# Interleaving prep and FFN steps into attention: every third key chunk instead of every second, without filler matmuls

## The chip, the cores and the metric

The kernel runs as one program on the eight cores of a Trainium2 chip. The time is that of one launch, in device microseconds, of the slowest core. Every core computes the output of half of one sequence; the cores do not exchange data.

## The reference

Input x has 4 sequences of 8192 tokens and 1024 features. Cut to what matters:

```python
xn = layernorm(x)                                   # no scale, no bias
q, k, v = split(xn @ w_qkv)                          # 16 heads of 64
q, k = rope(rmsnorm(q)), rope(rmsnorm(k))
s = softmax(q * 64**-0.5 @ k.T) @ v @ w_proj + b_proj
f = (silu(xn @ wg.T) * (xn @ wu.T)) @ wd.T           # hidden 3072, weights int / 127
out = x + s * silu(f)
```

Attention is not causal: 4096 queries of a core see all 8192 keys of the sequence.

## The kernel before

A core has NTOT = 8192 tokens for keys and values and NOWN = 4096 own ones for queries, FFN and output. The program is written as lists of instructions for each engine, in the order of emission; every engine runs its own list in order, and semaphores carry the dependences. So the order in which the Python code emits is the order of work on each engine. The DMA queue of SyncE (SP) is in order too.

The stages:

1. Weights are converted to bf16 and stored in DRAM (lines 278 to 315).
2. A layer norm phase over 16 token tiles of 512 (lines 675 to 759) stores xn to xn_scr. Behind each tile from the third on, the generator `gen_prep` is stepped 26 times.
3. Attention (lines 809 to 940): 8 pairs of heads, in each 8 query tiles of 512, in each NCH = 64 chunks of 128 keys. For a chunk TensorE makes two score matmuls side by side into one half of ps_s (two halves, so two chunks), ScalarE one exponential of 128x1024 at line 859, and TensorE two matmuls of the values into ps_pv and, in every second chunk, four for the sums into ps_z, for chunks two or three back. At the end of each chunk `pump()` is called: 8 x 8 x 64 = 4096 calls. At the end of a query tile VectorE works out the reciprocals of the sums (lines 886 to 912), and `flush`, emitted with the third chunk of the next tile (at the end of a pair: right away), has TensorE wait for them (zib) and broadcast them.
4. The output projection and the gating with the FFN result (lines 946 to 1007).

Two Python generators hold work that is emitted step by step, one step for each `next`:

- `prep_pairs` (line 321), for each of the 8 pairs: one step that loads weights; for each of 16 token tiles one that loads xn (into xnp, one buffer, which is free when the V projection of the tile before has read it, lines 356 and 494) and the RoPE tables; for K, and for own tiles (the first 8) for Q too, a job of four steps: eight projection matmuls, the matmul for the norm, the matmul that broadcasts it with RoPE on VectorE, and a second norm whose maximum bounds the scores; one step for the V projection and its store; and one at the end of a pair that makes its bias for the exponential, cbias, by way of two small DMAs. A step of a tile whose xn is not stored yet only yields.
- `ffn_units` (line 535), for each of 8 own tiles: one step of loading xn, for each of 24 blocks a load of weights, a gate projection and an up projection of eight matmuls each, and for each of 8 output blocks a load and a down projection of 24 matmuls. Its elementwise work runs on VectorE and ScalarE. It uses ps_b, prep uses ps_a.

Each pair of attention needs its K, Q and V from DRAM and its cbias. Ahead of a pair, the loop of lines 811 and 812 steps `gen_prep` until the pair is prepared, with nothing in between; then GpSimd issues three loads (line 814) that wait for the end of attention of the pair before as well. After the last pair whatever is left in the generators is emitted (line 942).

`pump` (line 775) steps, on calls 1, 5, 9, ..., prep, and on calls 3, 7, 11, ..., FFN; where one generator is at its end, the other. When both are, every call emits a filler, a 128x512 matmul of zeros into ps_a (`keepwarm`).

Of the kernel before, what the change touches and what calls it, by code (L numbers as in the profile page):

```python
# [66 lines left out]
def build_program(NTOT=8192, NOWN=4096, TT=512, QT=512):  # L67
# [35 lines left out]
    with ExitStack() as es:  # L103
        E = es.enter_context
        zeros = E(nc.sbuf_tensor("zeros", [128, 512], BF16))
# [113 lines left out]
        ps_a = E(nc.psum_tensor("ps_a", [128, 512], F32))  # L219
# [16 lines left out]
        def mm(out, lhsT, rhs, start, stop, tp=None, waits=(), inc=None):  # L236
            def f(e, o=out, l=lhsT, r=rhs, st=start, sp=stop, tp=tp):
                return e.matmul(o, l, r, start=st, stop=sp, tile_position=tp)  # L238
            return P.emit("pe", f, waits=waits, inc=inc)
# [4 lines left out]
        def ac(fn, waits=()):  # L244
            return P.emit("ac", fn, waits=waits, inc="ac")

        bank = {k: {"w": None, "r": None} for k in
                ("s0", "s1", "s2", "s3", "pv", "z", "a", "b")}
# [29 lines left out]
        for c in range(NC):  # L278
# [5 lines left out]
                waits=[el, ev_bst0[sl]])  # L284
            ev_stg[sl] = ec
            ev_bst0[sl] = dma("sy", "gbst%d" % sl, wqkv_scr[c], bst[sl][:, 0:3072],
                              waits=[ec])
# [12 lines left out]
        for i, (rows, src, dst) in enumerate(wlist):  # L300
# [6 lines left out]
                     waits=[ev_stg_free[slot], ev_wq_all])  # L307
            ec = dv(lambda e, it=it, bt=bt: e.tensor_copy(out=bt, in_=it),
                    waits=[el, ev_bst[slot]])
# [365 lines left out]
        for tt in range(NTT):  # L675
# [7 lines left out]
            for c in range(NC):  # L683
                ev_xf[sl] = dma("sy", "sxf%d" % sl, xf[sl][c][:, :],
                                x_fm[c * 128:(c + 1) * 128, t0:t0 + TT],
                                waits=wx if c == 0 else ())
            ev_xf_free[sl] = []
            evxb = None
            for c in range(NC):
# [5 lines left out]
                      waits=[evxb])  # L695
            evA = evB = None
            for c in range(NC):
# [16 lines left out]
                     waits=[em])  # L714
# [5 lines left out]
                     waits=[evB, em2])  # L720
# [10 lines left out]
                    waits=[ea])  # L731
            eba = mm(pa_[:, 0:TT], onesf[0:1, 0:128], a_row[:, :], True, True,
                     waits=[ea, bank[na_]["r"]], inc="pe")
            ebb = mm(pb_[:, 0:TT], onesf[0:1, 0:128], b_row[:, :], True, True,
                     waits=[eb, bank[nb_]["r"]], inc="pe")
# [4 lines left out]
            for c in range(NC):  # L740
# [4 lines left out]
                    waits=wts + ([ev_xn_rd] if (c == 0 and ev_xn_rd) else []))  # L745
# [17 lines left out]
            next(gen_prep)  # L763
        npump = [0]
        gens = [gen_prep, gen_ffn]
        gdone = [False]
        dfirst = [True]

        def keepwarm():
            w = [bank["a"]["r"]] if dfirst[0] else ()  # L770
            dfirst[0] = False
            mm(ps_a[:, 0:512], zeros[:, 0:128], zeros[:, 0:512], True, True,
               waits=w)

        def pump():
            npump[0] += 1
            if gdone[0]:
                keepwarm()
                return
            r = npump[0] % 4  # L780
            if r == 1:
                g, h = gens[0], gens[1]
            elif r == 3:
                g, h = gens[1], gens[0]
            else:
                return
            try:
                next(g)
            except StopIteration:
                try:  # L790
                    next(h)
                except StopIteration:
                    gdone[0] = True
                    keepwarm()
        ev_kvqf = None
        ev_pfree = [None, None, None]
        ev_ost_free = None
# [11 lines left out]
        for p in range(NP):  # L809
# [11 lines left out]
            for qt in range(NQT):  # L821
                q0 = qt * QT
                mm(ps_pv[:, 0:QT], zeros[:, 0:128], zeros[:, 0:QT], True, False,
                   waits=[ek, bank["pv"]["r"]])
# [24 lines left out]
                for c in range(NCH):  # L849
                    hf = c % 2  # L850
                    so = hf * 1024
                    mm(ps_s[:, so:so + QT], kb[sl][0:64, c * 128:(c + 1) * 128],
                       qb[sl][0:64, q0:q0 + QT], True, True, tp=(0, 0),
                       waits=[ek, ev_sexp[hf]])
                    ev_s = mm(ps_s[:, so + 512:so + 512 + QT],
                              kb[sl][64:128, c * 128:(c + 1) * 128],
                              qb[sl][64:128, q0:q0 + QT], True, True, tp=(64, 0),
                              inc="pe")
                    ev_exp[c] = ac(lambda e, c=c, so=so, p=p: e.activation(  # L859
                        out=pr6(c), in_=ps_s[:, so:so + 1024], func=AF.Exp,  # L860
                        bias=cbias[:, p:p + 1], scale=1.0),
                        waits=[ev_s] + pfree[c % 6])
                    pfree[c % 6] = []
                    ev_sexp[hf] = ev_exp[c]
                    if c == 2:
                        if pend_flush[0] is not None:
                            pend_flush[0]()
                            pend_flush[0] = None
                        mm(ps_z[:, 0:QT], zeros[:, 0:128], zeros[:, 0:QT], True,
                           False, waits=[bank["z"]["r"]])  # L870
                    if c >= 2:
                        emit_pv(c - 2)
                    if c >= 3 and c % 2 == 1:
                        emit_z(c - 3)
                    pump()
# [4 lines left out]
                          True, inc="pe")  # L880
                evc2 = mm(ps_z[:, 0:1], zeros[:, 0:128], zeros[:, 0:1], False,
                          True, inc="pe")
# [5 lines left out]
                         waits=[evc1, st["oraw_free"][osl]])  # L888
                bank["pv"]["r"] = eor
                ez0 = dv(lambda e: e.tensor_copy(out=zt[:, :], in_=ps_z[:, 0:QT]),  # L890
                         waits=[evc2, st["zt_free"]])
                bank["z"]["r"] = ez0
                ec1 = dv(lambda e: e.tensor_copy(out=zc1[:, :], in_=zt[64:65, :]),
                         waits=[ez0])
                ec2 = dv(lambda e: e.tensor_copy(out=zc2[:, :], in_=zt[96:97, :]),
                         waits=[ez0])
                ec3 = dv(lambda e: e.tensor_copy(out=zc3[:, :], in_=zt[32:33, :]),
                         waits=[ez0])
# [11 lines left out]
                        waits=[eg_])  # L910
                eib = dv(lambda e: e.tensor_copy(out=zib[:, :], in_=zi[:, :]),  # L911
                         waits=[ei])
# [35 lines left out]
        for dd in range(NC):  # L948
            ev_ob.append(dma("sy", "sob", ob[dd][:, :], o_scr[dd],
                             waits=bar_pr if dd == 0 else ()))  # L950
        ev_c1 = ev_c2 = None
        for dd in range(NC):
            e1_ = dma("sy", "swp0", xcb[0][:, :],
                      w_proj[dd * 128:(dd + 1) * 128, 0:512],
                      waits=[ev_c1] if ev_c1 else bar_pr)
            e2_ = dma("sy", "swp1", xcb[1][:, :],
                      w_proj[dd * 128:(dd + 1) * 128, 512:1024],
                      waits=[ev_c2] if ev_c2 else bar_pr)
# [11 lines left out]
        for oo in range(NC):  # L970
            ev_sfm = None
            for qt in range(NQT):
# [3 lines left out]
                for dd in range(NC):  # L976
                    w0 = ([ev_wp, ev_c1, ev_ob[-1], bank[bnk]["r"]]
                          if dd == 0 else ())
                    evm = mm(SBANK[bnk][:, 0:QT], wpb[dd][:, oo * 128:(oo + 1) * 128],
                             ob[dd][:, qt * QT:(qt + 1) * QT], dd == 0, dd == NC - 1,  # L980
                             waits=w0, inc="pe" if dd == NC - 1 else None)
# [4 lines left out]
                    waits=[evm, e3])  # L986
                bank[bnk]["r"] = ev_sfm
            for ft in range(NFT):
# [6 lines left out]
                         waits=[ev_xc[slot]])  # L995
# [14 lines left out]
               waits=[("sout0", P.cnt["sout0"]), ("sout1", P.cnt["sout1"])])  # L1010
# [101 lines left out]
```

How the kernel before makes its waits and increments, by code:

```python
        def closure(eng_obj, fn=fn, nw=tuple(nw), inc=inc, a=a):  # L54
            for s, v in nw:
                eng_obj.wait_ge(sems[s], v)
            r = fn(eng_obj)
            if inc is not None:
                r.then_inc(sems[inc], a)
```

## Time and profile before

| | us |
|---|---|
| median of the 2 runs | 10528.75 |
| lowest and highest | 10504.13, 10553.36 |
| the profiled execution | 10385.56 |
| its span (core 7) | 10383.9 |
| spans of the eight cores | 10324.0 to 10383.9 |

Busy shares of the span on the profile's page: TensorE 66% (6874.3 us, 37898 matmuls), weight loads 22%, ScalarE 48%, VectorE 33%, GpSimd 0%. The exponential of line 859 alone is 4096 instructions and 4312.5 us. On the page, busy time is the union of an engine's instructions, idle time is put down to what was waited for last, and PEclk is the granted clock of TensorE as a share of 2.4 GHz; here it takes the two levels 0.5 (1.2 GHz) and 1.0. The mean over the span is 0.785 on core 7. All lines of instructions of TensorE are L238, that of the helper `mm`, so they are told apart by the tensors they write.

### The profile page before, as it was taken

Reading aid. Unit: us, or ns where it says so; the run is one execution under the profiler, and the core shown is the slowest. Engines: PE = TensorE matmul, PEld = TensorE weight load, DVE = VectorE, ACT = ScalarE, POOL = GpSimd, SP = SyncE. Lnnn points to the kernel's source line nnn. Section 1 sums busy time; section 2 is a strip of 40 time slices with the busy share of each in tenths; the row PEclk is TensorE's granted clock in tenths of the full one; section 3 lists DMA queues with packets and bytes.
Section 4 is the critical chain, followed back from the end, with each engine's and each line's share of the span. In section 5 each row is a group of like instructions: output and inputs, shape, how many; then the busy total and the mean of one; then the engine's idle time right before and its main releaser. Section 6 shows DMA issues by size and latency. Waiting matters only on the chain.

```text
span 10383.9 us, 107561 instructions; the slowest of 8 cores (10324.0 to 10383.9 us)
## 1 busy us (share of the span) xinstructions
PE 6874.3 (66%) x37898; PEld 2276.8 (22%) x37898; DVE 3392.5 (33%) x5281; ACT 5033.1 (48%) x5281; POOL 12.9 (0%) x28
## 2 busy tenths in 40 slices
PE   0022222777777777778787788887875667888832
PEld 0011101222222222222222222222222222222211
DVE  1144343433343333333434323333433432111122
ACT  0000000665665656656666656656644446777710
POOL 0000000000000000000000000000000000000000
PEclk9955555888888888877887877777867778989966
DMA  5511222112211121122121211122111110000033
GB/s 160 152 60 59 68 68 81 56 56 78 79 47 62 64 77 60 55 66 64 67 67 60 78 61 45 59 74 73 48 56 54 60 52 17 2 22 2 2 109 102
DMA packets 526060, 655.11 MB, mean 63 GB/s; under 512 B 76004, under 2 KB 370916, under 8 KB 520420
## 3 DMA queue, kind: packets, MB, share of 16 engines
q1 hardware_dynamic: 522084, 606.29, 18.7%
q0 software_dynamic: 3456, 41.94, 1.0%
q8 instruction: 320, 5.24, 0.2%
q14 instruction: 200, 1.64, 0.1%
HBM read 530.59 MB, written 117.44 MB: 62 GB/s over the span
## 4 chain that ended last, share of the span: by engine, by line
PE 52%; DVE 17%; DMA 11%; ACT 8%; issue 6%; SPq 5%; DVEq 0%; ACTq 0%; POOL 0%; POOLq 0%
PE ps_b L238 12%; PE ps_s L238 12%; PE ps_a L238 11%; PE ps_pv L238 11%; PE ps_z L238 6%; SPq L233 5%; ACT big L859 4%; DVE zi L909 4%; DMA big<-ropes 3%; DMA big<-x_fm 2%; ACT big L581 1%; DVE big L575 1%; DMA big<-wgT 1%; DMA big<-wuT 1%; ACT big L578 1%
## 5 line engine op out<-in xcount | busy, mean ns | idle before, releaser
L859 ACT ACTIVATE big<-ps_s,cbias 128x1024 bf16<-128x1024 f32 x4096 | 4312.5, 1110 | 2155.8 <-PE ps_s L238 2134.8
L238 PE MATMUL ps_s<-big 64*128 64x512 bf16 (+1 forms) x8704 | 1891.5, 424 | 785.5 <-ACT big L859 480.4
L238 PE MATMUL ps_pv<-big 128*64 128x512 bf16 x8192 | 1826.8, 443 | 58.0 <-ACT big L859 57.0
L238 PE MATMUL ps_b<-big 128*128 128x512 bf16 x4608 | 1316.3, 443 | 6.3 <-DMA big<-wd_bf 5.8
L238 PE MATMUL ps_a<-big 128*128 128x128 bf16 (+1 forms) x5632 | 802.6, 309 | 595.4 <-DMA big<-ropes 579.2
L238 PEld LDWEIGHTS ps_s<-big 64*128 64x128 bf16 (+1 forms) x8704 | 479.3, 95 | 2102.0 <-issue 2069.1
L238 PE MATMUL ps_z<-big,onesb 128*1 128x512 bf16 x8192 | 862.2, 411 | 0.0
L238 PEld LDWEIGHTS ps_pv<-big 128*64 128x64 bf16 x8192 | 463.2, 109 | 1134.0 <-issue 1134.0
L238 PEld LDWEIGHTS ps_a<-big 128*128 128x128 bf16 x5632 | 455.0, 112 | 902.0 <-issue 834.4
L238 PEld LDWEIGHTS ps_b<-big 128*128 128x128 bf16 x4608 | 466.6, 109 | 734.7 <-issue 510.7
L238 PE MATMUL ps_z<-zeros 128*128 128x512 bf16 (+1 forms) x256 | 97.3, 380 | 628.9 <-DVE zib L911 575.7
L387 DVE COPY big<-ps_a 128x512 f32<-128x512 f32 x192 | 132.6, 691 | 1140.0 <-PE ps_a L238 1139.9
L399 ACT ACTIVATE ln<-ps_a,eps 2x512 f32<-2x512 f32 x192 | 127.6, 665 | 721.4 <-PE ps_a L238 721.4
L238 PE MATMUL ps_a<-zeros 128*128 128x512 bf16 x1146 | 440.7, 385 | 15.8 <-DVE redm L459 15.8
L238 PE MATMUL ps_a<-big,ones1b 128*1 128x512 bf16 x64 | 34.4, 538 | 584.8 <-DVE big L691 584.8
L909 DVE RECIPROCAL zi<-zln 1x1024 f32<-1x1024 f32 x64 | 418.6, 6541 | 7.0 <-DVE zln L906 0.5
L886 DVE COPY oraw<-ps_pv 128x512 f32<-128x512 f32 x64 | 44.3, 692 | 1140.1 <-PE ps_z L238 1140.0
L238 PE MATMUL ps_a<-big,bones 128*2 128x512 bf16 x384 | 169.3, 441 | 359.6 <-DVE big L449 299.9
L578 ACT ACTIVATE big<-big 128x512 f32<-128x512 f32 x192 | 120.8, 629 | 474.8 <-DVE big L575 474.7
L602 DVE TENSOR_TENSOR big<-ps_b,big 128x512 bf16<-128x512 f32 x192 | 132.6, 691 | 585.9 <-PE ps_b L238 585.9
L575 DVE TENSOR_SCALAR big<-ps_b 128x512 f32<-128x512 f32 x192 | 132.8, 692 | 524.0 <-PE ps_b L238 513.9
L238 PEld LDWEIGHTS ps_z<-big,onesb 128*1 128x1 bf16 x8192 | 182.4, 79 | 534.3 <-issue 534.3
(110 smaller groups left out, 3683.4 us busy)
## 6 DMA issues: line engine op xcount, KB each, us to landing
big<-xn_scr SPq DMA_DIRECT2D x1088, 128.0 KB, 2.4
big<-x_fm SPq DMA_DIRECT2D x192, 256.0 KB, 4.0
big<-wg_bf SPq DMA_DIRECT2D x192, 256.0 KB, 3.6
big<-wu_bf SPq DMA_DIRECT2D x192, 256.0 KB, 3.7
big<-wd_bf SPq DMA_DIRECT2D x192, 256.0 KB, 3.7
big<-ropec SPq DMA_DIRECT2D x128, 256.0 KB, 3.2
big<-ropes SPq DMA_DIRECT2D x128, 256.0 KB, 3.9
xn_scr<-big SPq DMA_DIRECT2D x128, 128.0 KB, 1.7
```

The lines of the kernel that those rows point to most:

```text
L233: return P.emit(q, lambda e, d=dst, s=src: e.dma_start(out=d, in_=s), waits=waits, inc=sem)
L238: return e.matmul(o, l, r, start=st, stop=sp, tile_position=tp)
L387: ekraw = dv(lambda e, b=psk: e.tensor_copy(out=kraw[:, :], in_=b[:, 0:TT]), waits=[evk, ev_kraw_free])
L399: elr = ac(lambda e, b=psk: e.activation(out=ln1[:, :], in_=b[0:2, 0:TT], func=AF.Ln, bias=eps6[:, 0:1], scale=1.0 / HD), waits=[evn])
L575: ee0 = dv(lambda e: e.tensor_scalar(out=sg1[:, :], in0=ps_b[:, :], scalar1=-Q127, scalar2=43.0, op0=ALU.mult, op1=ALU.min), waits=[evg, e ...
L578: ee1 = ac(lambda e: e.activation(out=sgate[:, :], in_=sg1[:, :], func=AF.Exp), waits=[ee0, ev_sg_free])
L581: ee2 = ac(lambda e: e.activation(out=sg1[:, :], in_=sgate[:, :], func=AF.Ln, bias=onebias[:, 0:1], scale=1.0), waits=[ee1])
L602: evh = dv(lambda e, hh=hh: e.tensor_tensor(out=hbuf[hh][:, :], in0=ps_b[:, :], in1=sg1[:, :], op=ALU.mult), waits=[et0, evu, ev_h[hh]] + ...
L859: ev_exp[c] = ac(lambda e, c=c, so=so, p=p: e.activation(out=pr6(c), in_=ps_s[:, so:so + 1024], func=AF.Exp, bias=cbias[:, p:p + 1], scale ...
L886: eor = dv(lambda e, osl=osl: e.tensor_copy(out=oraw[osl][:, :], in_=ps_pv[:, 0:QT]), waits=[evc1, st["oraw_free"][osl]])
L909: ei = dv(lambda e: e.reciprocal(out=zi[:, :], in_=zln[:, :]), waits=[eg_])
```

## The change

The filler goes, and `pump` acts on every third call (1, 4, 7, ...), again with prep and FFN in turn. Calls after the end of both generators emit nothing.

```diff
-        gdone = [False]
-        dfirst = [True]
-
-        def keepwarm():
-            w = [bank["a"]["r"]] if dfirst[0] else ()
-            dfirst[0] = False
-            mm(ps_a[:, 0:512], zeros[:, 0:128], zeros[:, 0:512], True, True,
-               waits=w)
 
         def pump():
             npump[0] += 1
-            if gdone[0]:
-                keepwarm()
+            if npump[0] % 3 != 1:
                 return
-            r = npump[0] % 4
-            if r == 1:
+            if (npump[0] // 3) % 2 == 0:
                 g, h = gens[0], gens[1]
-            elif r == 3:
+            else:
                 g, h = gens[1], gens[0]
-            else:
-                return
             try:
                 next(g)
             except StopIteration:
                 try:
                     next(h)
                 except StopIteration:
-                    gdone[0] = True
-                    keepwarm()
+                    pass
```

## Rows read from the trace of the kernel before

**Rows 1.** Exponentials of line 859 by pair: window, its length, ACT busy (instructions), clock, DMA.
```profile
1804.80:2801.60 996.80, 532.48 (x512) 0.88 0.20 62
2822.10:3848.50 1026.40, 533.88 (x512) 0.85 0.19 60
3869.40:4929.30 1059.90, 535.91 (x512) 0.82 0.19 61
4947.50:5950.10 1002.60, 535.40 (x512) 0.83 0.19 59
5968.20:7066.30 1098.10, 543.27 (x512) 0.75 0.19 60
7085.80:8284.50 1198.70, 540.14 (x512) 0.75 0.16 51
8302.60:9170.40 867.80, 544.61 (x512) 0.84 0.07 21
9188.60:9894.60 706.00, 546.84 (x512) 0.91 0.01 2
```

**Rows 2.** Timeline, mixed stretch: start, length, engine, line, operation, count, idle before and releaser.
```profile
3004.68 4.13 ACT L859 ACTIVATE big<-ps_s,cbias 128x1024 bf16<-128x1024 f32 x4 [1.35 <-PE ps_s L238]
...
3015.72 0.39 PE L238 MATMUL ps_s<-big 64*128 64x512 bf16 x2 [2.18 <-ACT big L859]
```

**Rows 3.** Waits of TensorE from 1804.8 to 7782: total us, times, longest.
```profile
PE ps_z L238 <- DVE zib L911: 393.7, 43, 12.5
...
PE ps_a L238 <- DMA big<-ropes: 88.4, 37, 6.1
```

**Rows 4.** Groups of instructions by line: the zeros matmuls into ps_a.
```profile
L238 PE MATMUL ps_a<-zeros 128*128 128x512 bf16 x1146 | 440.7, 385 | 15.8 <-DVE redm L459 15.8
```

**Rows 5.** Timeline of the layer norm phase: one prep tile, and two back to back.
```profile
1328.65 3.63 SPq L233 DMA_DIRECT2D big<-xn_scr  x8
...
1336.28 3.57 PE L238 MATMUL ps_a<-big 128*128 128x512 bf16 x8 [21.46 <-DMA big<-ropes]
...
1356.31 0.33 SPq L233 DMA_DIRECT2D v_scr<-big  x1
...
642.34 0.32 SPq L233 DMA_DIRECT2D v_scr<-big  x1
642.83 3.64 SPq L233 DMA_DIRECT2D big<-xn_scr  x8
```

**Rows 6.** Timeline at the end of a prep pair.
```profile
1696.14 0.59 PE L238 MATMUL ps_a<-big,bones 128*2 128x512 bf16 x1 [5.16 <-DVE big L449]
...
1701.45 0.21 PE L238 MATMUL ps_a<-zeros 128*128 128x1 bf16 x1
...
1709.59 0.66 POOL L233 DMA_DIRECT2D big<-kt_scr  x1 [1708.90 <-DVE cbias L526]
```

**Rows 7.** Timeline at the boundary of pairs 1 and 2.
```profile
3850.51 0.53 POOL L233 DMA_DIRECT2D big<-kt_scr  x1 [1045.65 <-PE ps_z L238]
...
3862.46 0.59 PE L238 MATMUL ps_z<-zeros 128*128 128x512 bf16 x1 [12.46 <-DVE zib L911]
```

**Rows 8.** Pair 7 with its filler: timeline, then windows of all engines with PEclk.
```profile
9464.23 0.58 PE L238 MATMUL ps_z<-zeros 128*128 128x512 bf16 x1 [9.44 <-DVE zib L911]
...
9561.90 0.39 PE L238 MATMUL ps_s<-big 64*128 64x512 bf16 x2
...
9564.18 0.39 PE L238 MATMUL ps_s<-big 64*128 64x512 bf16 x2
...
9472.00:9546.00 74.00, 70.50 (x434) 21.30 (x432) 5.00 (x9) 65.76 (x63) 0.00 (x0) 1.00 0.00 1
9458.20:9471.70 13.50, 6.53 (x22) 1.44 (x22) 7.16 (x4) 1.87 (x2) 0.00 (x0) 0.50 0.03 10
```

**Rows 9.** Timeline at half clock: ps_s of two successive chunks.
```profile
3845.52 0.61 PE L238 MATMUL ps_s<-big 64*128 64x512 bf16 x2
...
3846.63 0.61 PE L238 MATMUL ps_s<-big 64*128 64x512 bf16 x2
```


## Prediction

> **What bounds the kernel now.** I read first the windows of the attention's exponentials, pair by pair [rows 1]. The spans of the eight pairs, first to last exponential, are 997, 1026, 1060, 1003, 1098, 1199, 868 and 706 us. Ahead of pair 0 lie 1804.8 us, behind pair 7 489 us (the span's end, 10383.9, less 9894.6); between two pairs there are about 20.5 us (2801.6 to 2822.1). So 8090 us of the span are attention, and its speed depends on what is interleaved: in pairs 0 to 4, with steps of both generators, 5183.8/40 = 129.6 us for a query tile of 64 chunks; in pair 7, where only the filler of keepwarm is left, 706/8 = 88.2.
>
> Then the timeline of a mixed stretch [rows 2]: ScalarE makes four exponentials in 4.13 us, 1.03 us each, and waits when TensorE is in a step of eight matmuls. TensorE is in order, and ps_s has room for two chunks, so a long step leaves ScalarE dry and a late exponential stops TensorE (2.18 us at 3015.72). Neither engine bounds alone: they take turns. The list of TensorE's waits over pairs 0 to 4.5 [rows 3] shows the other stalls: 393.7 us for zib, the reciprocal chain at each tile's end (43 waits, 9.2 us each), and 88.4 us for RoPE tables.
>
> **The count of steps, from the code.** A prep pair has 1 + 8 x 10 + 8 x 6 + 1 = 130 steps (own token tiles 10, the others 6), an FFN tile 1 + 24 x 3 + 8 x 2 = 89. In the layer norm phase prep is stepped 14 x 26 = 364 times, of which 215 find no stored xn and emit nothing; 149 count, which is pair 0 and 19 steps of pair 1. Left for attention are 891 prep and 712 FFN steps, 1603 in all. Attention has 4096 pump calls. Before, every second one fires: 128 prep steps a pair, just what a pair needs, so no pair waits. FFN is done at call 2851, prep alone goes on to 3207, and the last 890 calls give a filler. The row of the zeros matmuls into ps_a agrees: 1146 = 890 + 2 x 128 of the V projections [rows 4].
>
> After, every third call fires, which is 171 in a pair, half of them prep: 85 or 86. The loop ahead of each pair (lines 811 and 812) makes up the rest with nothing interleaved: 111 - 86 = 25 steps ahead of pair 1, and 44 or 45 ahead of each of pairs 2 to 7, 293 together. 597 FFN steps are done by pair 7; its 115 others take calls to 3931. No step is left behind pair 7.
>
> **Cost of a burst.** The forced 45 steps are the end of token tile 8 and the tiles 9 to 15, all with a K job only. Such a tile alone is in the layer norm phase [rows 5]: its load is issued at 1328.65, its K matmuls start 7.6 us later, at 1336.28, and the V store, which ends the tile, is issued at 1356.31: 27.7 us. Nothing overlaps two tiles, since xnp has one buffer: where two tiles come back to back, the next load is issued at 642.83, 0.5 us behind the V store of 642.34. I take 27.7 + 0.5 + 0.4 for variation = 28.6 us. Seven are 200. Tile 8's remainder is about 6 (as long as from 1696.14, the norm matmul, to 1701.66). The chain to cbias and to the K/V load's issue takes from 1701.66 to 1709.59, 8 us [rows 6]. At the boundary the load is now issued at once behind the last matmul (3850.51) while TensorE waits 12.46 us for the flush [rows 7]; after the change the burst stands behind this flush, and the load behind the burst. That costs some 14 us more. Sum: 200 + 6 + 8 + 14 = 228 us for each of six bursts, and 4 x 28.6 + 8 + 14 = 136, say 128 with its first load already there, for the first. In all 1496 us. ScalarE can cover none of it: it has two chunks.
>
> **Gain in the tiles.** A tile of 129.6 us is 9.2 of stall at its end and 32 slots of (129.6 - 9.2)/32 = 3.76 us. After it has 21.33 slots, each one chunk longer. That chunk is not shown in this place. From below it costs TensorE's own rhythm at the full clock: two chunks from 9561.90 to 9564.18 are 2.28 us, in which seven groups of matmuls follow each other (two ps_s, two ps_pv, one ps_z, two fillers), 0.33 each; a chunk is two and a half of them, 0.82 [rows 8]. From above it is the same at half clock: 1.11 us from one ps_s to the next (3845.52 to 3846.63), which is two groups of 0.555, so 1.39 for a chunk [rows 9]. I take ScalarE's 1.03, since more free chunks mean that exponentials set the pace. So 9.2 + 21.33 x (3.76 + 1.03) = 111.4. The waits for tables (88.4 us over 45 tiles, 2 a tile) mostly go, as prep's steps are six chunks apart instead of four: I take 110. The bounds give 105 (0.82, all these waits gone) and 119 (1.39). Pair 7: 342 calls with FFN steps alone, which are heavier, 5.34 tiles at 125 (my estimate: FFN's projections and 24-matmul down steps raise TensorE's work in a slot by a third of a microsecond and up, 15 us a tile); and 2.66 tiles bare, 64 x 1.03 + 9.2 + 5 for half clock behind the stall = 80. That is 881.
>
> The filler itself is 0.33 us a call [rows 8]: 64 of them are 21 us a tile, but ScalarE's 66 us leave the bare tile at 80 instead of 88.
>
> **Sum.** Pair 0 with the gap and first burst: 880 + 20.5 + 128 = 1029 against 1017, +11. Pairs 1 to 6: 6 x (880 + 20.5 + 228) = 6771 against 6366 (2822.1 to 9188.6), +405. Pair 7: 881 against 706, +175. Together +591 us. Against the profiled execution's own 10386 us that gives 10977. The median of the runs shown is 10529, 1.4% above it; on that scale it is 11120. I state the middle, 11050.
>
> **Rivals.** (a) Full clock comes back. The granted clock is 0.88 to 0.75 in pairs 0 to 4 [rows 1], 0.83 in the mean. If TensorE at 1.2 GHz were what makes slots long, and thinner interleaving kept it at 2.4, a tile would be 9.2 + (110 - 9.2) x 0.83 = 93, held up to about 95 by ScalarE: 15 us less on 61 tiles, -915, so about 10140, faster. It breaks even at 100.3 a tile and is within 2% from 97 to 103.5. Against it: the dense filler stretch 9472 to 9546 has clock 1.00, and half clock sits right behind the 9.44 us wait for zib (9458 to 9472) [rows 8]; the change removes no such wait. The Trainium skill, "TensorE: Matmul & The Clock Gate", in "Seeing it yourself", says that dense matmuls on three or more cores of a die take it to 13/16 of the clock, by which thinner work could win clock back; the trace disagrees, since with all cores busy the dense stretch was granted 1.00.
>
> (b) Colder. A free chunk costs 1.39 and stays so: 119 a tile, +9 on 56 tiles, about 11550. For it speaks that the filler goes and TensorE idles more often between exponentials; against it, that mixed stretches with such small gaps hold long full-clock runs (0.85 and more in pairs 0 and 1). The same page, "What's actually happening", states that the throttled state is the default and activity lifts it; that would push this way.
>
> (c) Cheap bursts. If the next tile's xn load were hidden after all, each tile would lose its 7.6 us (1328.65 to 1336.28): 46 x 7.6 = 350, so 10700. The single xnp buffer and its wait at line 356 speak against it.
>
> **Chances.** Forecast 0.67 (own range 10800 to 11300); (a) in full or by half 0.15; (b) 0.11; (c) 0.07. About 2% is what a measurement of this kernel tells from no change, 10318 to 10740. From (a) come faster 0.05 and most of same, 0.12 with a part of (c); slower 0.83. The range 10700 to 11450 leaves out (a) and the end of (b).
>
> **What would show it.** Right: seven bursts, with exponential-to-exponential gaps near 250 us (150 ahead of pair 1), in them about 28.6 us from one V store to the next; tiles of about 110 us in pairs 0 to 6; no zeros matmuls into ps_a beyond 256; the first 1805 and the last 489 us unchanged. Wrong: tiles under 104, by a mean clock above 0.9, or gaps under 200.

## Result: 9.6% slower, and where the time lies

| | before | after |
|---|---|---|
| median, all executions | 10469.9 us (10 runs) | 11318.2 us (11 runs) |
| ratio | | 1.0957, 95% interval 1.0897 to 1.1016 |
| profiled execution's span | 10383.9 us (core 7) | 11399.9 us (core 3) |

The direction was as forecast, and so was the cost of the bursts; the gain in the tiles was not. 11050 us on the forecast's base of 10529 is a ratio of 1.050, with a range up to 1.0875. The measured ratio lies above it, though the median of 11318 us is itself within 10700 to 11450, since the kernel before was faster here than in the two runs that were shown. (In many executions some cores are granted 0.81 of the clock, a third value beside 0.5 and 1.0, for hundreds of microseconds where others get 1.00, so ratios compare the executions with the least of it, and a core or a die (cores 0 to 3 or 4 to 7) is named below where it was chosen for having little or none.)

The third value is in the profiled execution of the kernel before as well; that there are only two levels, as said above, is wrong. In pair 7, where TensorE does the same work in every tile, core 7 has both (window, length, PE, PEld, DVE, ACT, POOL busy, clock, DMA share, GB/s):

```profile
9192.00:9279.00 87.00, 83.65 (x449) 22.42 (x448) 5.20 (x9) 71.08 (x64) 0.00 (x0) 0.81 0.00 1
9472.00:9546.00 74.00, 70.50 (x434) 21.30 (x432) 5.00 (x9) 65.76 (x63) 0.00 (x0) 1.00 0.00 1
```

So a mean clock of 0.75 to 0.83 doesn't say how long TensorE was at half clock. On core 7 of the kernel before that was 0.27 of the time in pairs 0 to 4, with 0.21 at 0.81; on core 3 of the changed kernel 0.29 in pairs 0 to 6, with 0.25 at 0.81. Cores without any 0.81 have the same share of half clock: 0.27 on core 6 of e1_no_filler (below; up to pair 5 it does what the kernel before does), 0.30 on core 7 of the changed kernel in pairs 0 to 4.

The exponentials of the changed kernel by pair (their line is L846 now), which answer to [rows 1]. Columns: window, length, ACT busy (instructions), clock, DMA share, GB/s:

```profile
1806.80:2711.30 904.50, 529.79 (x512) 0.86 0.14 44
2866.90:3782.80 915.90, 533.13 (x512) 0.82 0.14 42
4042.20:4967.40 925.20, 533.23 (x512) 0.78 0.13 41
5214.20:6143.30 929.10, 533.54 (x512) 0.78 0.13 41
6385.40:7323.70 938.30, 531.10 (x512) 0.82 0.14 43
7576.90:8504.00 927.10, 531.73 (x512) 0.81 0.14 42
8751.50:9689.70 938.20, 533.65 (x512) 0.78 0.14 42
9938.20:10906.00 967.80, 528.15 (x512) 0.80 0.11 32
```

Read the gaps from them: 2711.3 to 2866.9 is 155.6 us, and the six others are 242 to 259 us, where there were about 20. Summed up against before:

| part | before | after | change | forecast |
|---|---|---|---|---|
| ahead of pair 0 | 1804.8 | 1806.8 | +2 | 0 |
| pairs 0 to 6 | 7250.3 | 6478.3 | -772 | -1090 |
| pair 7 | 706.0 | 967.8 | +262 | +175 |
| seven gaps | 133.5 | 1653.1 | +1520 | +1496 |
| behind pair 7 | 489.3 | 493.9 | +5 | 0 |
| span | 10383.9 | 11399.9 | +1016 | +581 |

(The forecast's pairs are 8 x 110 x 7 = 6160 against 7250; its own sum of 591 is 10 higher than this column's, since it took 20.5 us for every old gap, and they are 133.5/7 = 19.1 in the mean.) The gaps came out as forecast to 24 us. The tiles did not: 6478.3/56 = 115.7 us in pairs 0 to 6 instead of 110 (core 3; 113.6 on core 7 in pairs 0 to 4), and pair 7 took 968 instead of 881.

The filler is gone, as [rows 4] against this group's count shows: 256 are the V projections' own.

```profile
L238 PE MATMUL ps_a<-zeros 128*128 128x512 bf16 (+1 forms) x256 | 91.4, 357 | 66.2 <-DVE redm L459 66.2
```

A burst, from the timeline ahead of pair 2 (start, length, engine, what): two stores of V, and between them one forced token tile. It answers to [rows 5].

```profile
3805.44 0.32 SPq L233 DMA_DIRECT2D v_scr<-big  x1
3805.86 3.70 SPq L233 DMA_DIRECT2D big<-xn_scr  x8
...
3835.70 0.33 SPq L233 DMA_DIRECT2D v_scr<-big  x1
3836.11 3.71 SPq L233 DMA_DIRECT2D big<-xn_scr  x8
...
3845.38 1.01 PE L238 MATMUL ps_a<-big 128*128 128x512 bf16 x2 [10.63 <-DMA big<-ropes]
```

3835.70 - 3805.44 = 30.3 us a tile, where I had 28.6 from the layer norm phase; the next load is issued only behind the V store, at 3836.11, and the matmuls that need it start at 3845.38.

### The profile page after: what moved, and what is told of

Read it like the earlier page. It is cut to its first block, busy times and chain, and to the rows that moved or that the text cites. A ratio compares the mean times of both kernels' runs of the same rounds, so it can differ in the third digit from the quotient of the medians.

```text
span 11399.9 us, 105883 instructions; the slowest of 8 cores (11265.8 to 11399.9 us)
## 1 busy us (share of the span) xinstructions
PE 6886.3 (60%) x37008; PEld 2301.1 (20%) x37008; DVE 3399.2 (30%) x5281; ACT 4986.8 (44%) x5281; POOL 12.9 (0%) x28
## 4 chain that ended last, share of the span: by engine, by line
PE 47%; DVE 17%; ACT 13%; DMA 10%; issue 8%; SPq 4%; DVEq 0%; ACTq 0%; POOL 0%; POOLq 0%
PE ps_s L238 11%; PE ps_b L238 11%; PE ps_a L238 10%; PE ps_pv L238 10%; ACT big L846 8%; PE ps_z L238 5%; SPq L233 4%; DVE zi L896 4%; DMA big<-ropes 3%; DMA big<-x_fm 2%; ACT big L581 1%; DVE big L575 1%; ACT big L578 1%; DMA big<-v_scr 1%; DMA big<-wuT 1%
## 5 line engine op out<-in xcount | busy, mean ns | idle before, releaser
L846 ACT ACTIVATE big<-ps_s,cbias 128x1024 bf16<-128x1024 f32 x4096 | 4254.7, 1119 | 1838.3 <-PE ps_s L238 1828.0
L238 PE MATMUL ps_s<-big 64*128 64x512 bf16 (+1 forms) x8704 | 1951.6, 438 | 1149.6 <-ACT big L846 833.6
L238 PE MATMUL ps_pv<-big 128*64 128x512 bf16 x8192 | 1887.0, 458 | 41.3 <-ACT big L846 41.0
L238 PE MATMUL ps_a<-big 128*128 128x128 bf16 (+1 forms) x5632 | 946.6, 348 | 838.3 <-DMA big<-ropes 829.9
L238 PE MATMUL ps_b<-big 128*128 128x512 bf16 x4608 | 1253.5, 427 | 11.4 <-DMA big<-wd_bf 10.4
L238 PE MATMUL ps_z<-big,onesb 128*1 128x512 bf16 x8192 | 890.4, 424 | 0.0
L238 PEld LDWEIGHTS ps_a<-big 128*128 128x128 bf16 x5632 | 548.4, 129 | 1182.1 <-issue 1140.3
L578 ACT ACTIVATE big<-big 128x512 f32<-128x512 f32 x192 | 121.0, 630 | 477.3 <-DVE big L575 477.3
L406 DVE CAST rstdb<-rstdf 2x512 bf16<-2x512 f32 x192 | 79.7, 415 | 718.6 <-ACT rstdf L402 718.6
L588 DVE SCALAR_TENSOR_TENSOR big<-ps_b,big 128x512 f32<-128x512 f32 x192 | 132.8, 692 | 456.1 <-ACT big L585 456.1
```

Source lines behind the costliest of these rows:

```text
L406: erb = dv(lambda e: e.tensor_copy(out=rstdb[:, :], in_=rstdf[:, :]), waits=[err])
L578: ee1 = ac(lambda e: e.activation(out=sgate[:, :], in_=sg1[:, :], func=AF.Exp), waits=[ee0, ev_sg_free])
L588: et0 = dv(lambda e: e.scalar_tensor_tensor(out=sg1[:, :], in0=ps_b[:, :], scalar=Q127 * Q127, in1=sgate[:, :], op0=ALU.mult, op1=ALU.mult ...
L846: ev_exp[c] = ac(lambda e, c=c, so=so, p=p: e.activation(out=pr6(c), in_=ps_s[:, so:so + 1024], func=AF.Exp, bias=cbias[:, p:p + 1], scale ...
```

## Experiments

### Without the filler alone

```diff
-            mm(ps_a[:, 0:512], zeros[:, 0:128], zeros[:, 0:512], True, True,
-               waits=w)
```

> The kernel before without its filler matmuls, all else kept. Theory: the 890 calls that gave a filler are ScalarE-bound without it; their tiles fall from 88.7 us to the 77 to 80 us of the two bare tiles at the end of the changed kernel, so 13.9 tiles x 10 = 140 us less, about 1.3% faster than before. Rival (the filler holds the clock up): bare tiles stay at 88 or more, no gain or a loss; the granted clock of pair 7 falls from 0.91.

Measured: ratio 0.9877 (0.9823 to 0.9932). The bare tiles are 80 us, pair 7 took 625.2 instead of 706.0 (695.0 on core 2, which has no 0.81 there). The theory holds, a little over half of a tile's 21 us of filler was hidden by ScalarE. The clock of pair 7 did not suffer: 0.90 against 0.91 [rows 1], or 0.93 on that core 2. So the part of the change that removes the filler is worth 1.2% to the good, a small gain but clear of noise, where there are 13.9 bare tiles; the changed kernel has only 2.6 of them.

```profile
9057.50:9682.70 625.20, 474.26 (x3121) 146.21 (x3119) 91.74 (x84) 518.39 (x512) 0.00 (x0) 0.90 0.01 2
```

### Bursts in the kernel before

```diff
             if r == 1:
+                if (npump[0] // 4) % 3 == 2:
+                    return
                 g, h = gens[0], gens[1]
```

> The kernel before, but every third of prep's turns in a pump is left unused, so prep gets 85 of the 130 steps a pair needs and the rest is forced ahead of pairs 1 to 5 (25, 45, 45, 44, 45 steps); FFN keeps its rate and filler stays. Theory (bursts are the loss): the gaps ahead of pairs 1 to 5 are 155 and four of 250 us instead of 20.5, +1050; tiles up to call 2851 have 26.7 steps and take about 123 us instead of 130, -310; prep alone then lasts 508 chunks at about 168 a tile instead of 356; together about +900 us, 8 to 9% slower. Rival (the rate of stepping is the loss, bursts are hidden): gaps under 100 us, total within 2%.

Measured: ratio 1.0875 (1.0794 to 1.0955). The gaps are 155.8, 247.0, 246.1, 242.4 and 244.5 us, then 18.6 and 18.4. Tiles of pairs 0 to 4 are 125.6 us on this core 7 and 123.7 on core 2, which has no 0.81; I expected 123. This kernel uses five of six of the old turns and has the filler, yet it is almost as slow as the changed one. So forced steps are enough to make it slower, and the rival (bursts hidden) falls.

### xn one token tile ahead

```diff
-        xnf = [[ar3.a(512) for _ in range(NC)] for _ in range(2)]
+        xnf = [[ar3.a(512) for _ in range(NC)]] * 2
         ...
+        xnp2 = [xnp, [xnx[c] for c in range(NC)]]
         ...
+                    if tt not in ahead:
+                        load_xn(tt)
+                    if tt + 1 < NTT and ev_xnspill[tt + 1] is not None:
+                        load_xn(tt + 1)
+                    evx = er1 = er2 = ahead[tt]
```

> The changed kernel with xn for the next token tile of prep loaded one tile ahead into a second buffer (room for it comes from single buffering the FFN's xn). Theory: of the 28.6 us that a forced token tile takes, 8 are its load; they go in 46 forced tiles, so the gaps ahead of pairs 2 to 7 fall from 248 to about 193 us, and the total by 360 us against the changed kernel, to about 6% over the kernel before. Rival (the load overlaps something else already, the chain of norms sets the burst): gaps stay at 240 or more. Tiles in both: 112 to 116 us.

Measured: ratio 1.0533 (1.0462 to 1.0603), against 1.0957. The gaps are 121.0 ahead of pair 1 and then 182 to 187, 64 us less in the mean; tiles are 115.0 on core 7 and 113.7 on core 1, which has no 0.81. Three V stores in the burst ahead of pair 2, and the first K matmuls:

```profile
3741.69 0.33 SPq L235 DMA_DIRECT2D v_scr<-big  x1
3741.76 3.57 PE L240 MATMUL ps_a<-big 128*128 128x512 bf16 x8 [1.02 <-DVE big L496]
...
3762.19 0.33 SPq L235 DMA_DIRECT2D v_scr<-big  x1
...
3782.43 0.33 SPq L235 DMA_DIRECT2D v_scr<-big  x1
```

The matmuls of the next tile start 0.07 us behind the V store instead of 9.7, and a tile is 20.2 to 20.5 us. That confirms the price of a burst term by term: about 10 us of load and 20 of chain through three engines for each forced tile. The edit makes two changes, the second buffer and the earlier place in SyncE's in-order queue. By the order of the queue the buffer alone would leave the load behind the V store; no run has it alone.

### Every fourth chunk

```diff
-            if npump[0] % 3 != 1:
+            if npump[0] % 4 != 1:
                 return
-            if (npump[0] // 3) % 2 == 0:
+            if (npump[0] // 4) % 2 == 0:
```

> The changed kernel with every fourth call in place of every third. 16 steps in a tile; 47 steps are forced ahead of pair 1 and 66 ahead of pairs 2 to 7; 136 FFN steps are left behind pair 7. By the burst price of 28.6 us for a token tile with K alone and 43.9 with K and Q, gaps of about 260 and 345 us. Theory (a freed chunk costs 1.1 to 1.2 us, so few steps are saved in time): tiles of 106 to 108 us. Rival (steps are what a tile costs, 1.8 us each, as I reckoned before): tiles of 101 us or less. Total about 11850 us, 13 to 14% slower than before.

Measured: ratio 1.1695 (1.1578 to 1.1811), above the 13 to 14% expected, mostly since the 136 FFN steps behind pair 7 took 4.5 us each with nothing beside them (1100 us from the last exponential to the end, against 494), more than I had allowed. The gaps are 256.2 and then 339 to 343 us, as reckoned. The tiles of pairs 0 to 6 are 5888.9/56 = 105.2 us, just under the theory's 106 to 108 and clear of the rival's 101.

```profile
sum 5888.90, PE 4661.75 PEld 1468.57 DVE 1644.40 ACT 4111.38 POOL 0.00; mean PE 665.96 PEld 209.80 DVE 234.91 ACT 587.34 POOL 0.00
```

With 9.2 us taken off for the tile's end, a slot is 3.76 us at two chunks, (115.7 - 9.2)/21.33 = 4.99 at three and (105.2 - 9.2)/16 = 6.00 at four. By this the third chunk costs 1.23 us, the fourth 1.01. A price per chunk of 1.1 to 1.2 us, the theory, fits neither well; what differs is looked at below, under the gain in the tiles.

### Less ScalarE work in the FFN's steps

Two of the three activations of each gate block are left out in both kernels, so the FFN's result is not the reference's. Shortened:

```diff
-                    ee1 = ac(... out=sgate, in_=sg1, func=AF.Exp ...)
-                    ee2 = ac(... out=sg1, in_=sgate, func=AF.Ln ...)
-                    ee3 = ac(... out=sgate, in_=sg1, func=AF.Exp, scale=-1.0)
+                    ee3 = ac(... out=sgate, in_=sg1, func=AF.Exp, scale=-0.01)
```

> The changed kernel with two of the three activations of each FFN gate block left out (its exponential and logarithm, 1.45 us of ScalarE with the gap), so the FFN's result isn't the reference's. There are 2.9 gate blocks in a tile of pairs 0 to 6. Theory A (a freed chunk costs more than ScalarE's 1.03 us because ScalarE is behind with the steps' own activations): tiles fall from 115.7 by 4 us to about 111.5, the total by about 250 us. Theory B (it costs more because TensorE is at half clock in a part of the time): tiles stay within 1.5 us.

> The kernel before with the same two activations of each FFN gate block left out; 4.3 blocks in a tile of pairs 0 to 4. Theory A: TensorE, not ScalarE, sets the denser slots, so the tiles of 129.6 gain less for each block than in the changed kernel: under 4 us a tile. Theory B: no difference in either. If they gain 6 us or more (1.45 for each block), ScalarE's part is as large here, and does not explain why the changed tiles were slower than reckoned.

Measured on core 1 of each, which has no 0.81 in its clock: the changed kernel's tiles take 5934.2/56 = 106.0 us, those of the kernel before 4760.0/40 = 119.0. First the changed kernel with less ScalarE work, windows of pairs 0 and 2 and the sum over pairs 0 to 6 (columns as in the windows above):

```profile
1802.10:2643.40 841.30, 670.86 (x4200) 228.78 (x4200) 285.89 (x427) 569.97 (x586) 0.00 (x0) 0.91 0.15 48
...
3886.30:4728.90 842.60, 680.04 (x4107) 223.68 (x4105) 286.48 (x429) 572.22 (x588) 0.00 (x0) 0.89 0.14 45
...
sum 5934.20, PE 4748.75 PEld 1582.24 DVE 2007.78 ACT 4007.69 POOL 0.00; mean PE 678.39 PEld 226.03 DVE 286.83 ACT 572.53 POOL 0.00
```

The kernel before with the same cut, pairs 0 and 1 and the sum over pairs 0 to 4:

```profile
1783.20:2701.90 918.70, 758.46 (x4705) 266.09 (x4705) 373.37 (x587) 592.75 (x619) 0.00 (x0) 0.90 0.22 67
2720.80:3693.50 972.70, 789.58 (x4730) 272.21 (x4729) 372.42 (x586) 597.13 (x625) 0.00 (x0) 0.87 0.20 64
...
sum 4760.00, PE 3898.59 PEld 1359.57 DVE 1865.01 ACT 2992.75 POOL 0.00; mean PE 779.72 PEld 271.91 DVE 373.00 ACT 598.55 POOL 0.00
```

The tiles to set beside are those of cores without 0.81: core 7 of the changed kernel, pair 1 and the sum over pairs 0 to 4, 4544.2/40 = 113.6 us,

```profile
2860.40:3767.40 907.00, 713.73 (x4107) 230.37 (x4105) 286.10 (x428) 607.65 (x636) 0.00 (x0) 0.85 0.13 42
...
sum 4544.20, PE 3560.42 PEld 1153.77 DVE 1433.16 ACT 3032.97 POOL 0.00; mean PE 712.08 PEld 230.75 DVE 286.63 ACT 606.59 POOL 0.00
```

and core 6 of e1_no_filler, pair 1 and the sum over pairs 0 to 4, 5112.0/40 = 127.8:

```profile
2836.40:3866.70 1030.30, 814.13 (x4730) 274.55 (x4729) 372.48 (x587) 645.54 (x695) 0.00 (x0) 0.86 0.19 60
...
sum 5112.00, PE 4048.00 PEld 1380.80 DVE 1864.51 ACT 3227.86 POOL 0.00; mean PE 809.60 PEld 276.16 DVE 372.90 ACT 645.57 POOL 0.00
```

So 7.6 us of a tile went in the changed kernel and 8.8 in the kernel before, 2.6 and 2.0 for each block left out (2.95 in a tile of the one, 4.35 of the other). Whole spans say the same: the die with the higher clock takes 10686 us in the median of its cores where the changed kernel's takes 11223, and 9898 where the kernel before takes 10241, 2.8 and 1.8 us for each of the 192 blocks. B's "within 1.5" is wrong. A has the order right, more for each block in the changed kernel, and both sizes wrong; by my own condition the 8.8 us in the kernel before speak against ScalarE's own work as what tells the two kernels apart.

The time between the starts of exponentials shows where it went. The chunks from one gate step to the next step took 7.32 us and now take 5.74 in the changed kernel, 5.80 and now 4.26 in the kernel before: 1.6 and 1.5 less, the 1.45 us of the two activations. The rest went in steps whose work is unchanged. There the clock was higher: the share of time at half clock in the tiles fell from 0.30 to 0.21 in the changed kernel and from 0.27 to 0.22 in the kernel before.

On these cores the third chunk costs (113.6 - 9.2)/21.33 - (127.8 - 9.2)/32 = 4.89 - 3.71 = 1.19 us (before rounding) with the activations, and 4.54 - 3.43 = 1.11 without two of them.

### Spreading the steps

No filler; first FFN thinned so that it lasts as long as prep (a), then prep and FFN five to four on every second call (b). The diff is shortened:

```diff
+ (a)       k, r = divmod(npump[0], 4)
+           if r == 1:                       # prep, as before
+           elif r == 3 and (k + 1) * 712 // 1020 > k * 712 // 1020:   # FFN
+ (b)       k, r = divmod(npump[0], 2)
+           if r == 0: return
+           if k % 9 % 2 == 0:               # prep, else FFN
```

> No filler, prep on every fourth call as before (so nothing is forced ahead of a pair), and FFN's 712 steps thinned to 7 of 10 of its turns, so that it accompanies prep to the end. Steps in all, 27 a tile. By the tiles measured at 21.3 and 32 steps (115.7 and 129.6) a tile takes about 122, and 8 x 20.5 of gaps stay: attention about 7800 instead of 8090 us. Expected 0.97 of the kernel before, mostly by the 168 us tiles of prep alone that go. Rival (prep alone was slow by its own chain and stays slow when FFN is thin): tiles at 128 and more, ratio 0.99 to 1.01.

> No filler, every second call fires as before, prep and FFN in the ratio 5 to 4, so that both end at call 3207 and nothing is forced; the last 890 calls are bare. If a step added to a dense tile is cheaper than one added to a bare tile (1.3 against 1.74 us, from tiles of 78.5, 115.7 and 129.6 us at 0, 21.3 and 32 steps), this beats the even spread: 50.1 tiles at 130 and 13.9 at 79, attention about 7740 with its gaps, ratio 0.96 to 0.965. If the cost of a step is the same everywhere, both are equal.

Measured: (a) 10147 and 10257 us, (b) 10199 and 10269, beside 10254 for the kernel before on the same chip. Taken so, neither gain came. But in the profiled execution of (a), the one of 10257 us, every core is at 0.81 for 2470 to 2700 us. Where it is not, the tiles are as forecast, 2886.0/24 = 120.3 us against about 122, as the windows of pairs 0 to 2 on core 5 show:

```profile
1796.00:2755.20 959.20, 758.87 (x4505) 255.18 (x4505) 347.94 (x549) 618.69 (x654) 0.00 (x0) 0.84 0.18 56
2775.70:3732.30 956.60, 754.30 (x4498) 253.85 (x4497) 346.50 (x548) 619.13 (x656) 0.00 (x0) 0.85 0.18 56
3755.50:4725.70 970.20, 768.12 (x4505) 255.77 (x4504) 344.33 (x543) 618.72 (x654) 0.00 (x0) 0.84 0.19 56
```

In another execution the die with the mean clock of 0.80 takes 9958 us in the median of its cores, against 10241 to 10246 for the kernel before on the same chip (0.81): 0.97, as forecast, and 157 us below e1_no_filler (10115). So the even spread is a gain, and the rival (tiles at 128 and more) falls. For (b) the same comparison gives 10171 to 10193 (0.80), 0.99 to 1.00 of the kernel before: here no gain came. In (a) the seventh and eighth tiles of pairs 0 to 3 took 125 to 159 us, against 102 to 132 for the six others; those hold prep's K-only token tiles, whose load comes once in six steps. In (b) the dense tiles (pairs 0 to 4) are 133.0 us where those of the kernel before are 127.8 (e1_no_filler, likewise without 0.81). In these tiles TensorE waits 3.7 us a tile for the tables' load instead of 1.9 and 3.9 for VectorE's squares (L449) instead of 1.4. (b) puts two steps of prep next to each other once in nine, and the arithmetic from tiles of 78.5, 115.7 and 129.6 us did not see that they have a chain to wait for.

### xn ahead in the kernel before

The edit of e5_xn_ahead in the kernel without filler, and in (a):

> The kernel before without filler and with xn loaded one token tile ahead (the edit of e5_xn_ahead). Theory: with stepping on every second call the load is a wait of 2 us a tile in pairs 0 to 4, but in the 5.6 tiles where prep runs alone (168 us each in e1_no_filler) the chain with its 8 us load sets the pace, so they fall to 140 to 155; together 100 to 200 us below e1_no_filler, ratio 0.97 to 0.98. Rival (only bursts profit): 0.988 as e1_no_filler.

> The even spread of e8_even_spread with xn one tile ahead. Its tiles 6 and 7 of a pair, which hold prep's K-only token tiles, took 139 to 159 us in pairs 0 to 3 against 118 to 127 for the others, by the load that comes every 6 steps. Theory: those fall to about 125, 40 us a pair; ratio 0.95 to 0.97 of the kernel before. Rival: the other steps of prep set them; ratio as e8.

Measured: 9871 and 9990 us without the spread, 9796 with it, beside 10317, 10326 and 10356 for the kernel before, ratios of 0.96 to 0.97 and 0.95. The stretch where prep is alone (tiles of 152 to 173 us in e1_no_filler) fell to 122 to 156. The rival, that only bursts profit, falls. By the die with the higher clock (median of its cores) the first is at 9829 to 9852 us, some 275 below e1_no_filler's 10115 and more than the 100 to 200 expected, and the spread at 9753 to 9792, so the spread itself is worth some 65 us here, against 157 without the early load. The last tiles of a pair still stand out (139, 153, 151 us at the ends of pairs 0 to 2 on core 1, where I expected 125).

### The reciprocal at a tile's end on ScalarE

Shortened; a wait that keeps zib until it is read is in it too.

```diff
-                ei = dv(lambda e: e.reciprocal(out=zi[:, :], in_=zln[:, :]), ...
-                eib = dv(lambda e: e.tensor_copy(out=zib[:, :], in_=zi[:, :]), ...
+                ei = ac(lambda e: e.activation(out=zi[:, :], in_=zln[:, :],
+                        func=AF.Ln, scale=2.0 ** -64), waits=[eg_])
+                eib = ac(lambda e: e.activation(out=zib[:, :], in_=zi[:, :],
+                        func=AF.Exp, scale=-1.0, bias=bln64[:, 0:1]), ...
```

> e10_no_filler_xn, with the reciprocal of the sums at a tile's end made by ScalarE as exp(-ln z) (two activations of 1x1024) in place of VectorE's reciprocal of 6.5 us and its cast. ScalarE is dry in that stall. Theory: the wait of TensorE for zib falls from 12.5 to about 8 us at most, 4 to 5 us for each of 64 tiles, 290 us and a little for less half clock behind it; ratio 0.94 to 0.95. Rival (the stall is hidden by other work in mixed tiles): only the bare tiles gain, under 100 us.

Measured: 9638 us in one execution, beside 10317, 10326 and 10356 before: ratio 0.93, and 232 us below e10_no_filler_xn, of the 290 expected. TensorE's waits in attention, first with VectorE's reciprocal (e10), then without (columns: total us, times, longest):

```profile
PE ps_s L240 <- ACT big L865: 645.4, 787, 2.9
PE ps_z L240 <- DVE zib L917: 553.1, 60, 12.5
```
```profile
PE ps_s L240 <- ACT big L866: 936.1, 811, 6.9
...
PE ps_z L240 <- ACT zib L919: 60.4, 8, 7.8
```

The 553 us for zib are 60 us now, but 290 of them came back as waits for exponentials: in a mixed tile 3.4 us is what is left of the gain (pairs 0 to 4: 1007.5 to 980.6 us in the mean), in a bare one likewise (80 to 77).

### Both together

> The even spread with xn ahead (e11_spread_xn) and the reciprocal on ScalarE (e12_scalar_reciprocal). Theory: the two gains add, since the spread takes the stretch of prep alone and the reciprocal the tile ends: the spread was 50 to 75 us better than the dense order, so about 9570 us, ratio 0.93. Rival: with ScalarE now waited for more often (936 us in e12 against 645 in e10), spreading steps over all tiles gains nothing more; 9640 or above.

Measured: 9687 us, beside 10290 to 10318: ratio 0.94. Read so, the rival holds. But cores 4 to 7 are at 0.81 for 1014 to 1092 us in that execution and cores 0 to 3 not at all, and these take 9593 us in the median (9584 on the die with the higher clock in another execution), where e12_scalar_reciprocal takes 9604 to 9635. So the two gains add in part: the spread is worth 157 us without the early load, 65 with it and some 30 with the reciprocal on ScalarE too, where 50 to 75 were expected. The last figure compares two chips and is small, so it is a hint and no more. e10_no_filler_xn to e13_spread_recip all beat both kernels, the last two beat the kernel before by 6 to 7%.

## Why the prediction was right, and where it failed

**The count of steps: right.** 25 and 44 or 45 forced steps, nothing forced in e1, nothing left behind pair 7, 256 zeros matmuls. The gaps and the matmuls show it; counted through the code call by call it comes out the same.

**The cost of a burst: right.** 1520 us against 1496 in sum. The row from the layer norm phase carried over because the same work ran in both places, with nothing beside it: in 29 us around that tile (1328 to 1357) TensorE has 45 matmuls and 9.0 us, VectorE 8.5 and ScalarE 1.3, in 30 us of the burst (3806 to 3836) 45 matmuls and 8.9, 8.5 and 1.3. A forced tile was 30.3 instead of 28.6; of it 9.7 are the load, for which I had 7.6. The allowance of 14 us for the flush was in place. e4 shows that bursts are enough, e5 shows their parts.

**The gain in the tiles: too large, the step that failed.** It is the sum 9.2 + 21.33 x (3.76 + 1.03), cut to 110 us a tile, which measured 115.7. The forecast's slot, from one step to the next, was the old one plus a chunk, 3.76 + 1.03 us, cut to (110 - 9.2)/21.33 = 4.73 for the waits for tables; the measured one is 4.99. Pairs 0 to 4 of the kernel before, the sum row of windows with all engines:

```profile
sum 5183.80, PE 4184.22 PEld 1396.02 DVE 1865.85 ACT 3240.88 POOL 0.00; mean PE 836.84 PEld 279.20 DVE 373.17 ACT 648.17 POOL 0.00
```

The changed kernel, pairs 0 to 6:

```profile
sum 6478.30, PE 5160.22 PEld 1625.88 DVE 2008.17 ACT 4257.40 POOL 0.00; mean PE 737.17 PEld 232.27 DVE 286.88 ACT 608.20 POOL 0.00
```

TensorE's waits from the start of the first to the end of the last of these pairs (total us, times, longest), before:

```profile
PE ps_s L238 <- ACT big L859: 422.0, 313, 2.7
```

and after:

```profile
PE ps_s L238 <- ACT big L846: 705.0, 566, 2.9
PE ps_z L238 <- DVE zib L898: 476.1, 55, 12.5
```

Busy in a slot: 4184.2/40/32 = 3.27 us before and 5160.2/56/21.33 = 4.32 after, 1.05 more. The waits for exponentials come on top: 422.0/40/32 = 0.33 us a slot before, 705.0/56/21.33 = 0.59 after, 0.26 more. Other waits fell by 0.08. Together 1.23.

Where in the slot this lies can be read from the starts of the exponentials. The table has the mean time in us from one start to the next, chunks 9 to 60 of each tile, by the place in the slot; the interval with the step is the one in which TensorE does the step's matmuls.

| | with the step | free chunks | slot |
|---|---|---|---|
| before, core 7, pairs 0 to 4 | 2.57 | 1.06 | 3.63 |
| changed, core 3, pairs 0 to 6 | 2.73 | 1.01, 1.06 | 4.81 |
| e2_every_fourth, core 1, pairs 0 to 6 | 2.46 | 1.00, 1.07, 1.08 | 5.62 |
| no 0.81: e1_no_filler, core 6, pairs 0 to 4 | 2.53 | 1.05 | 3.58 |
| no 0.81: changed, core 7, pairs 0 to 4 | 2.64 | 1.01, 1.05 | 4.71 |

So the freed chunk itself costs 1.02 us, ScalarE's pace, as I had priced it. TensorE's 1.39 does show at half clock, but not in every chunk: of the free intervals that lie wholly at half clock (core 3, changed), the first behind the step is 1.39 us in the mean and the second 1.06. What I had put at nothing is a change of the interval with the step, which the old slot of 3.76 carries over as it was: it is 0.16 us longer, though the waits for tables in it are gone. With that a chunk costs 1.18, and 21.33 x (1.18 - 1.03) = 3.2 of the 5.7 us that a tile missed. The end of a tile costs more than the wait of 9.2: 129.6 - 32 x 3.63 = 13.3 us before, 13.1 after. I had left 4 of them in the slots, and so let a third of them go with the slots, which is 1.4 us. The cut for the table waits, from 111.4 to 110, is 1.4 more. (The three make 6.0; the tile's end is 0.2 shorter after the change, and 0.1 is rounding.)

Why the interval with the step grew is open. TensorE's time at half clock went only from 0.27 to 0.29 or 0.30, and with four chunks to a slot the same interval is 2.46, shorter than with two. ScalarE's work in the steps has a part in it: without the two activations (e7 and e6, core 1 of each) the interval grows by 0.09, from 2.23 to 2.31, and the free chunk costs 0.99. One rival no run tests: every third call makes all FFN steps fall on even calls, straight behind the four matmuls for the sums, while in the kernel before and in e2_every_fourth they fall on odd ones. Intervals with an FFN step are 3.33 us before, 3.49 changed and 3.14 with every fourth call, which would suit it; those with a prep step, on odd calls in all three, are 1.81, 1.95 and 1.90, and so grew as well.

Over 56 tiles the miss is 318 us. In pair 7, where the slots are FFN alone, 87 more came: its first six tiles took 811 us (9938.2 to 10749.2) where 5.34 x 125 + 0.66 x 80 = 720 were forecast. No run takes that estimate of 125 apart.

**The waits for tables: right in direction.** They went in the tiles (66.5/40 = 1.7 us a tile before, 0.2 after), while the interval that held them grew all the same. **Tile ends: right.** The wait for zib is 476.1/55 = 8.7 us, six of the waits in the gaps, taken as 9.2; what else a tile's end costs is in the 13 us above.

**The range.** The bounds of a tile, 105 and 119, held; the upper one would have given 11550. I cut the range at 11450 and placed the base between two scales, and so the ratio lay over its end.

**The rivals.** (a) full clock fell: half clock stayed at 0.26 to 0.30 of the time. In it I set aside what the Trainium skill, "TensorE: Matmul & The Clock Gate", says in "Seeing it yourself" of 13/16 of the clock, with "the trace disagrees", and that is a wrong reading of the trace: I had looked at one stretch of core 7, and 190 us ahead of it, in the same kind of work, the same core has 0.81 for 87 us (the windows in the section on the result). All eight cores of that execution have it, for 910 to 1640 us, though not all at the same time, and in e1_no_filler, with all eight cores in the same work, none has it. It doesn't move the forecast much, as both profiled executions have some, but the base of 129.6 us a tile has 2 us of it (127.8 without), and thinner work did not win it back. (b) colder fell as well: 119 was not reached on any core (113.5 to 115.6 in pairs 0 to 4), and half clock did not grow beyond 0.30. (c) fell for this kernel, and its price was low: e5 shows 64 us for seven forced tiles, 9 each.

## To carry to other kernels

Where work is interleaved by steps and some of it is due at a certain point, count the steps to that point before the rate is cut: what is missing comes due at once, alone, at the length of its dependency chain (here 30 us for a token tile), not at its engine time. When two engines take turns, the freed unit may well cost just what the slower one takes for it (here 1.02 us for a chunk), and still the slot grows by more: check whether the part of the slot that stays, here the interval with the step, and the fixed cost at a tile's end really stay. Before two tiles are compared, look at which levels their mean clock is made of. Loads that wait for a buffer and stand behind a store in the same queue are worth moving even where their wait looks small in the mean.

## What the runs showed of the hardware

Less ScalarE work meant less half clock on TensorE: leaving out 1.45 us of it for each gate block took the share of time at half clock in the changed kernel's tiles from 0.30 to 0.21 (mean clock 0.84 to 0.86, then 0.89 to 0.91, on cores without 0.81), and each block saved 2.6 us. The granted clock had a third value, 0.81, in long stretches on some cores and not on others: in the profiled execution of the kernel before, pair 4 took 1098 us at a mean clock of 0.75 on core 7 and 1032 us at 0.86 on core 2. The filler was little or no help to the clock: 0.91 (core 7) or 0.93 (core 2, no 0.81) in pair 7 with it, 0.90 without, where it cost 9 us of a tile. The reciprocal of 1x1024 on VectorE took 6.54 us (first line, from the changed kernel); logarithm and exponential on ScalarE took 1.05 and 1.15 (e12_scalar_reciprocal).

```profile
3789.36 6.54 DVE L896 RECIPROCAL zi<-zln 1x1024 f32<-1x1024 f32 x1
```
```profile
9013.58 1.05 ACT L916 ACTIVATE zi<-zln 1x1024 f32<-1x1024 f32 x1 [5.98 <-DVE zln L913]
9014.73 1.15 ACT L919 ACTIVATE zib<-zi,bln 1x1024 bf16<-1x1024 f32 x1
```
